# Attention heads in two 64-row halves, with score and max products of opposite halves interleaved

### What does this kernel compute?

```python
x = x + L0_attn(layernorm(x))              # 16 query heads of 8 features, one shared key and value head
x = x + L0_xattn(layernorm(x), ctx, ctx)   # 16 heads of 8 features, biases
x = x + L0_ffn(layernorm(x))               # 8 experts, the best 2 of each token
x = x + L1_attn(layernorm(x))              # 4 x 16 pairs attend across the batch, and a dynamic convolution
x = x + L1_xattn(layernorm(x), ctx)        # 16 heads, a relative bias on the logits
x = x + L1_ffn(layernorm(x))               # 8 experts, the nearest one of each token
# each attention:
scores = einsum('bhqd,bhkd->bhqk', q, k) / sqrt(8)
out = einsum('bhqk,bhkd->bhqd', softmax(scores), v).reshape(B, S, D) @ Wo
```

### What does the change do?

The stacks keep 8 heads in rows 0 to 63 and 8 in rows 64 to 127, where each head had all rows of its own; a max product reads 54 rows (96 before), a score product 56 (98 before). There are four stacks in place of three. At a head turn the four matmuls of a max and a score product are issued in turns, and the two products always lie in opposite halves. Small products move to the turns of the value quads, the output projection to a third pass behind, and the transposes of the output from the bank `miscA` to `miscB`. More warming matmuls stand before the first max product, the bias product of the second layer is made in a later pass, and some weights are loaded later. The expert front gets buffers of its own in place of a stack's. The diff, cut:

```diff
-ROWS_MAX = 96
-ROW_M = 96
-ROWS_ALL = 98
+ROWS_MAX = ROWS_QK + 6
+ROW_M = ROWS_MAX
+ROWS_ALL = ROW_M + 2
+HALF = 64
+HH = H // 2
-STACKS = 3
+STACKS = 4
-SCORES_LAG = 6
+SCORES_LAG = 7
 TICK = (
     (0, "negm", -1, 0),
     (0, "read_negm", -1, 0),
-    (1, "norm", 2, 0),
-    (2, "pv", -2, 2),
+    (0, "ont", -3, 0),
+    (0, "read_ont", -3, 0),
+    (0, "norm", 2, 0),
+    (0, "pv", -2, 1),
+    (3, "out", -3, 0),
+    (3, "read_out", -3, 0),
     (3, "xnt", 2, 0),
+    (3, "pv", -2, 2),
     (3, "load", 1, 0),
     (5, "read_xnt", 2, 0),
-    (7, "qk", 2, 0),
-    (7, "read_qk", 2, 0),
+    (8, "pv", -2, 3),
+    (8, "qk", 2, 0),
+    (8, "read_qk", 2, 0),
+    (8, "ot", -2, 0),
+    (8, "stat", 3, 0),
     (8, "weights", 0, 0),
     (12, "weights", 0, 1),
-    (13, "weights_in", 1, 0),
-    (7, "ot", -2, 0),
-    (7, "pv", -2, 3),
-    (9, "v", 2, 0),
-    (10, "fin", -2, 0),
-    (10, "read_fin", -2, 0),
-    (10, "stat", 3, 0),
-    (12, "read_v", 2, 0),
-    (12, "pv", -1, 0),
-    (12, "read_ont", -2, 0),
-    (13, "ont", -2, 0),
-    (15, "out", -2, 0),
-    (15, "pv", -1, 1),
-    (15, "read_out", -2, 0),
+    (13, "fin", -2, 0),
+    (13, "read_fin", -2, 0),
+    (13, "pv", -1, 0),
+    (13, "v", 2, 0),
+    (14, "read_v", 2, 0),
+    (14, "weights_in", 1, 0),
 )
-WARM_THIRD = 64
+WARM_THIRD = 44
+WARM_LOADS = 38
+def head_at(k):
+    return HH * (k % 2) + QUAD * (k // HH) + 2 * (k % QUAD // 2) + k // QUAD % 2
+def max_head_at(k):
+    return HH * (k % 2) + k // 2
+def rows_of(head, count):
+    return slice(HALF * (head // HH), HALF * (head // HH) + count)
...
-    for t in range(n + 2):
+    for t in range(n + 3):
         for h in range(H):
             m = H * (t - 1) + h - SCORES_LAG
             add("scores", m // H, m % H)
             add("max", t, h)
+            out.append(("heads", t, h))
...
-            eng.memset(rows, ONES_BF16).then_inc(done, 1)
+            eng.memset(stackK[i][:, :, :].rearrange("p h q -> p (h q)").bitcast(F32), ONES_BF16).then_inc(done, 1)
...
+            def max_half(m, c):
+                v, k = divmod(m, H)
+                h = max_head_at(k)
+                rows = rows_of(h, ROWS_MAX)
+                return pe.matmul(maxP[m % 2][:, c, :], stackQ[v % STACKS][rows, h % HH, c * P:(c + 1) * P],
+                                 stackK[v % STACKS][rows, keys_of(v, h), :], start=True, stop=True)
+            def scores_half(m, c):
+                v, k = divmod(m, H)
+                h = head_at(k)
+                rows = rows_of(h, ROWS_ALL)
+                return pe.matmul(scoresP[m % SBANKS][:, c, :], stackK[v % STACKS][rows, keys_of(v, h), c * P:(c + 1) * P],
+                                 stackQ[v % STACKS][rows, h % HH, :], start=True, stop=True)
...
                 if kind == "warm":
+                    if v == 1:
+                        pe.wait_ge(s_spill, 96)
...
+                elif kind == "heads":
+                    ahead = H * v + k if v < n else None
+                    behind = H * (v - 1) + k - SCORES_LAG
+                    if not 0 <= behind < H * n:
+                        behind = None
+                    if ahead is not None:
+                        if k < 2:
+                            pe.wait_ge(s_load[k], loaded(v))
+                        if ahead >= 2:
+                            pe.wait_ge(s_max, ahead - 1)
+                        max_half(ahead, 0)
+                    if behind is not None:
+                        if behind % H == 0:
+                            if ahead is not None:
+                                max_half(ahead, 1).then_inc(s_max_mm, 1)
+                            pe.wait_ge(s_mrows, 32 * (behind // H + 1))
+                        if behind >= SBANKS:
+                            pe.wait_ge(s_exp, behind - SBANKS + 1)
+                        scores_half(behind, 0)
+                    if ahead is not None and (behind is None or behind % H):
+                        max_half(ahead, 1).then_inc(s_max_mm, 1)
+                    if behind is not None:
+                        scores_half(behind, 1).then_inc(s_scores, 1)
```

More of the change, by code:

```diff
@@ L140 @@
 DRAIN = (
[L141 to L145, removed]
+    (0, 4, ("fstat", range(0, 6))),
+    (0, 4, ("froot", range(0, 1))),
+    (0, 12, ("fnorm", range(0, 6))),
+    (1, 4, ("fstat", range(6, 7))),
+    (1, 4, ("froot", range(1, 2))),
     (1, 0, ("fscale", range(0, 6))),
@@ L148, with group_at @@
     (1, 1, ("fcopy", range(0, 2))),
[L149 to L152, removed]
-)
+    (1, 4, ("fturn", range(2, 4))),
+    (1, 4, ("fcopy", range(2, 4))),
+    (1, 6, ("fturn", range(4, 6))),
+    (1, 6, ("fcopy", range(4, 6))),
+)
+BO_AT = 5
+LATE_WEIGHTS = (
+    (1, 9, "wo", 0),
+    (2, 9, "wo", 1),
+    (3, 9, "bv", 0),
+    (BO_AT, 1, "bvw", 0),
+    (BO_AT, 4, "bo", 0),
+)
+def head_at(k):
+    return HH * (k % 2) + QUAD * (k // HH) + 2 * (k % QUAD // 2) + k // QUAD % 2
+def group_at(k):
+    return 2 * (k % 2) + k % QUAD // 2
+def max_head_at(k):
+    return HH * (k % 2) + k // 2
+def rows_of(head, count):
+    return slice(HALF * (head // HH), HALF * (head // HH) + count)
 def attention_steps(n):
@@ L180, in attention_steps @@
     add("warm", 0, WARM_THIRD)
+    add("warm", 1, WARM_LOADS)
     for kind in ("load", "weights_in", "fload"):
         add(kind, 0)
-    for t in range(n + 2):
+    for t in range(n + 3):
         for h in range(H):
@@ L192, in attention_steps @@
             for at, kind, dv, k in TICK:
-                if at == h and (kind != "stat" or t + dv >= B):
+                if at + (t == 0 and kind == "norm") == h and (kind != "stat" or t + dv >= B):
                     add(kind, t + dv, k)
@@ L196, in attention_steps @@
                         add("root", t + dv)
+            for dt, at, kind, v in LATE_WEIGHTS:
+                if t == dt and at == h:
+                    out.append((kind, v, 0))
             for dt, at, (kind, units) in DRAIN:
@@ L270, in attention_phase @@
         s_w = sem("s_w")
+        s_wo = [sem(f"s_wo{i}") for i in range(len(layers))]
         s_bvw = sem("s_bvw")
@@ L312, in attention_phase, with keys_of, values_of, loaded @@
         SPLITS = WEIGHT_PIECES * E // n
-        n_w = sum(4 + (4 if i in biased else 0) for i in range(len(layers))) - 4
+        n_w = sum(3 + (2 if i in biased else 0) for i in range(len(layers))) - 3
         def layer(v):
             return layers[v // B]
-        def head_of(v, h):
+        def keys_of(v, h):
+            return 0 if layer(v)["mqa"] else h % HH
+        def values_of(v, h):
             return 0 if layer(v)["mqa"] else h
[L322 to L330, removed]
+        def loaded(v):
+            return 32 * (v + 1)
         def stats(v):
@@ L366, in _, with by_place @@
                 sp.dma_start(x_all[:, HALVES:TILES, :], x_dram[:, HALVES:TILES, :]).then_inc(s_x_in[1], 16)
-            for lay, w in zip(layers, W):
-                for k in ("wq", "wk", "wv", "wo"):
+            for i, (lay, w) in enumerate(zip(layers, W)):
+                for k in ("wq", "wk", "wv"):
                     sp.dma_start(w[k][:, :], lay[k]).then_inc(s_w0 if w is W[0] else s_w, 16)
                 if "bq" in w:
-                    for k in ("bq", "bk", "bv"):
+                    for k in ("bq", "bk"):
                         sp.dma_start(w[k][:, :], lay[k]).then_inc(s_w, 16)
-                    sp.dma_start(w["bo"][:, 0, :], lay["bo"].partition_broadcast(P)).then_inc(s_w, 16)
+                    sp.dma_start(w["bo"][:, 0, :], lay["bo"].partition_broadcast(P)).then_inc(s_wo[i], 16)
             if first_load:
                 sp.dma_start(ctxT[:, :], first_load["ctxT"]).then_inc(s_ctx, 16)
+            def by_place(i, k):
+                for at, src in ((0, 0), (1, 2), (2, 1), (3, 3)):
+                    sp.dma_start(W[i][k][32 * at:32 * at + 32, :], layers[i][k][32 * src:32 * src + 32, :]).then_inc(s_wo[i], 16)
             def load(v):
@@ L381, in load @@
                 elif first_load:
-                    sp.wait_ge(s_zeros, 2 * (v + 1))
+                    sp.wait_ge(s_zeros, v + 1)
+                    sp.wait_ge(s_kones if v < 2 else s_kones2, v % 2 + 1)
                 sp.wait_ge(s_spill, 96 * (v + 1))
                 for half in range(2):
-                    lo = half * H // 2
-                    sp.dma_start(stackQ[v % STACKS][0:ROWS_QK, lo:lo + H // 2, :],
-                                 scratch[v % 2, 0].rearrange("s (d h) q -> (s d) h q", h=H)[:, lo:lo + H // 2, :])\
+                    lo = half * HH
+                    at = half * HALF
+                    sp.dma_start(stackQ[v % STACKS][at:at + ROWS_QK, :, :],
+                                 scratch[v % 2, 0].rearrange("s (d h) q -> (s d) h q", h=H)[:, lo:lo + HH, :])\
                         .then_inc(s_load[half], 16)
[L389 to L396, removed]
+                    nk = 1 if layer(v)["mqa"] else HH
+                    sp.dma_start(stackK[v % STACKS][at:at + ROWS_QK, 0:nk, :],
```

(86 more changed lines are left out.)

36 lines of the change are left out of this document (14 added, 22 removed).

### What does the profiler show before the change?

One profiled execution on the slowest core, in us unless ns is written; L12 is line 12 of the kernel. 1 busy time (PEld: TensorE's weight loads), 2 busy tenths in 40 slices (PEclk: granted clock), 3 DMA queues, 4 the chain that ended last, 5 costly groups with the idle time before them and its releaser, 6 DMA issues. The chain is left out here.

```text
span 836.0 us, 16127 instructions
## 1 busy us (share of the span) xinstructions
PE 692.5 (83%) x5500; PEld 487.1 (58%) x5500; DVE 566.2 (68%) x1257; ACT 406.9 (49%) x848; POOL 419.5 (50%) x522
## 2 busy tenths in 40 slices
PE   7799999999999976999960866767799999777962
PEld 5356566656665565788850535666446665466752
DVE  5577687878888737454536878995477788735643
ACT  5347567767776701655531451101147677635530
POOL 6333433653651234777744439932353552434774
PEclk9579999999999968999985896979779999967986
DMA  6433323644642010111123100001565642010114
GB/s 183 116 91 98 105 86 90 148 103 105 149 107 40 3 51 9 52 55 52 53 76 85 23 2 1 1 0 48 135 157 125 141 118 60 2 51 20 52 55 122
DMA packets 73148, 62.05 MB, mean 74 GB/s; under 512 B 10058, under 2 KB 65034, under 8 KB 72906
## 3 DMA queue, kind: packets, MB, share of 16 engines
q1 hardware_dynamic: 69102, 52.90, 25.6%
q0 software_dynamic: 3968, 8.13, 3.1%
HBM read 34.39 MB, written 26.18 MB: 72 GB/s over the span
## 5 line engine op out<-in xcount | busy, mean ns | idle before, releaser
L624 DVE TENSOR_REDUCE self_cross_mx<-self_cross_maxP 128x2 f32<-128x512 f32 x256 | 163.2, 681 | 57.7 <-PE self_cross_maxP L716 56.8
L553 ACT ACTIVATE self_cross_prob<-self_cross_scoresP 128x512 f32<-128x512 f32 x256 | 139.6, 603 | 42.2 <-PE self_cross_scoresP L738 41.2
L716 PE MATMUL self_cross_maxP<-stackK,stackQ 96*128 96x256 bf16 x512 | 103.9, 287 | 7.2 <-DMA stackK<-part_scratch 3.7
L624 DVE TENSOR_REDUCE relative_mx<-relative_maxP 128x2 f32<-128x512 f32 x128 | 82.4, 684 | 33.7 <-PE relative_maxP L716 33.0
L738 PE MATMUL self_cross_scoresP<-stackQ,stackK 98*128 98x256 bf16 x512 | 97.9, 275 | 4.9 <-DMA stackQ<-self_cross_mparts 4.7
L553 ACT ACTIVATE relative_prob<-relative_scoresP 128x512 f32<-128x512 f32 x128 | 69.8, 599 | 25.5 <-PE relative_scoresP L738 24.9
L436 POOL TENSOR_TENSOR self_cross_parts<-self_cross_qk,self_cross_parts 128x512 bf16<-128x512 f32 x15 | 17.3, 1154 | 118.8 <-ACT self_cross_parts L523 56.6
L1301 POOL DMA_INDIRECT result_rows<-ffn_y,ffn_put x62 | 61.0, 984 | 22.1 <-issue 15.5
L1296 POOL DMA_INDIRECT stackQ<-token_rows,ffn_take x62 | 60.0, 968 | 23.5 <-issue 17.1
L753 PE MATMUL self_cross_outP<-self_cross_prob,Vp 128*32 128x256 f32 x1024 | 69.1, 388 | 1.2 <-ACT self_cross_prob L553 1.1
L1527 DVE TENSOR_TENSOR ffn_hlo<-ffn_hTP,ffn_hhi 128x512 fp32r<-128x512 f32 (+1 forms) x62 | 36.6, 590 | 46.4 <-ACT ffn_hhi L1384 46.4
(11 more groups left out here) (354 smaller groups left out, 1583.7 us busy)
## 6 DMA issues: line engine op xcount, KB each, us to landing
stackQ<-part_scratch SPq DMA_DIRECT2D x48, 192.0 KB, 3.3
part_scratch<-self_cross_parts SPq DMA_DIRECT2D x32, 192.0 KB, 2.4
stackK<-part_scratch SPq DMA_DIRECT2D x32, 192.0 KB, 4.8
part_scratch<-self_cross_parts SPq DMA_DIRECT2D x32, 128.0 KB, 2.3
self_cross_raw<-experts SPq DMA_DIRECT2D x8, 512.0 KB, 3.7
ffn_late<-result_rows SPq DMA_DIRECT2D x12, 256.0 KB, 4.0
part_scratch<-relative_parts SPq DMA_DIRECT2D x16, 192.0 KB, 3.0
relative_raw<-experts SPq DMA_DIRECT2D x8, 384.0 KB, 3.2
```

The source lines that it names most:

```text
L553: act.activation(prob[q % 2][:, m % QUAD, :, :].rearrange("p b c -> p (b c)"), scoresP[m % SBANKS][:, :, :].rearrange("p b c -> p (b c)"), ...
L624: dve.tensor_reduce(mx[v % 2][:, :, k:k + 1], maxP[m % 2][:, :, :], AX.X, ALU.max).then_inc(s_max, 1)
L716: ins = pe.matmul(maxP[m % 2][:, c, :], stackQ[v % STACKS][0:ROWS_MAX, k, c * P:(c + 1) * P], stackK[v % STACKS][0:ROWS_MAX, head_of(v, k) ...
```

### How long did it take before?

| | before |
|---|---|
| profiled execution | 837.76 us |
| its span | 836.0 us |
| PE busy | 692.5 us, 83% |
| DVE busy | 566.2 us, 68% |
| ACT busy | 406.9 us, 49% |
| POOL busy | 419.5 us, 50% |
| mean granted TensorE clock | 0.886 |

### What happened to the run time?

The kernel now needs 7.2% more time.

The changed kernel took 899.08 us (median of 4 runs, 893.42 to 906.95) against 834.89 us before (median of 4 runs): a ratio of 1.072, 95% interval 1.068 to 1.076. The run of 906.95 us, over 1.5% above the fastest of its kernel, counts as slow and is left out of the ratio. The profiled execution has a span of 896.0 us (836.0 before).

What follows compares the result with a forecast made beforehand. TensorE was taken to bound the attention passes at 15.5 us, VectorE afterwards at 13.9; 35 us from steady passes plus 4 from the first, less 2 given back, made 835 - 37 = 798 us, range 778 to 826.

Steps and rivals of the forecast that it cites:

- The overlap: TensorE in the attention passes: max and score products on opposite row halves share the array, so 7.0 us become about 3.6.
- The stalls behind the groups: VectorE, per attention pass: about 0.9 us idle behind groups of small products, where a group with a quad lasts up to 1.9.
- The clock: Steady attention passes: no clock loss was counted; about 22 of 24 passes at 1.6 us saved each give 35 us.
- Draining a phase: Phase ends and fills: fills, an extra drain tick and more waits give back about 2 us.
- The warm start: First attention pass, at a mean clock of 0.64 in 30 to 60 us before the change: should give about 4 us.
- The way to the other side: TensorE: halves do not overlap, or eight or more 0.2 us drains a pass add about 38 us: 873; slower 0.07.

### Why was the prediction wrong?

**The main cause.** The kernel became 64 us slower because the small products of TensorE were put into four groups of 1.5 to 2.2 us at the value quads, while only two banks hold max products. With the small products spread again, and the halves and their overlap kept, the kernel took 827.09 us in place of 899.08: the order of work cost 72 us, and in the spread order the rest of the change gained about 1.5% (ratio to the kernel before 0.985, 0.981 to 0.990). Of the 70.4 us between the traces of the two, about 40 are what the groups cost in a pass at full clock, about 19 the lower clock that came with them (both estimates from the passes), and about 10 lie in the drains at the end of each phase.

**The overlap: right.** The forecast said that products on opposite row halves share the array as the four column matmuls of a value quad do. They do: both products of a head turn take 0.23 us together, where they took 0.44. With the overlap taken away and the small products spread, the kernel took 867.65 us, so the overlap is worth 40.6 us there, its effect on the clock included. TensorE's busy time in a pass fell from 15.22 to 13.54 us, not to the forecast's 11. The forecast's terms made up only 14 of the 15.5 us of a pass, and it took the saving from those 14. A change between half rows and full rows, which it left out of its sum, costs up to 0.19 us; what else fills the busy time was not taken apart.

**The stalls behind the groups: the step that failed.** The forecast allowed 0.9 us of idle VectorE in a pass, reasoning that a group of 1.9 us outlasts two maxima only a little. In a pass at full clock VectorE idled 4.31 us of 16.69 (2.95 of 15.22 before the change), 1.11, 1.67 and 1.13 us behind three of the groups. Two full banks, 1.36 us of maxima, at a group's start were assumed, and groups of up to 1.9 us; the groups lasted up to 2.23. And TensorE, relieved, has to wait for VectorE to free a bank shortly before the group, so when the group starts VectorE is already at work on what is left, about 0.82 us at each of the three. TensorE's saved time thus became waiting in front of the groups, and could not be used inside them. The kernel before showed the price: behind its value quads with a query-key product and with an output projection VectorE idled 1.70 and 0.89 us. The sum did not use them. With the query-key product alone moved away from its value quad, VectorE's idle time behind it fell from 1.67 to 1.05 us and a pass at full clock from 16.69 to 16.08.

**The clock: a term left out.** The sum had the clock at 1.00 in all steady passes. With the groups TensorE waits (before one fall it was busy 1.48 of 2.34 us), and its granted clock fell from the upper level to half of it in six of the 13 passes between the third and the last maxima of the first phase: a pass took 17.22 us at 1.00, 19.77 at a mean of 0.91 and 20.97 at 0.84. With the products spread it stayed at 1.00 in the steady passes. With one group of the four broken up the kernel took 870.49 us; the passes gained 29.9 us, of which the shorter idle time explains about 11 and the higher clock the rest (an estimate from passes at full clock). With the groups kept and the overlap taken away, nine of the 13 passes fell below 1.00, so it is the grouping and not the relief of TensorE that goes with the fall. What made the clock fall at one group and not at another stays open.

**Draining a phase: far too small.** An allowance of 2 us stood for fills, the extra pass and waits. From the last maxima to the last value quad the two phases lost 9.8 and 6.2 us. In VectorE's queue the expert front's normalization (turn 12) now stands ahead of the division that ends a pass (turn 13; it was turn 10 before). VectorE waits 3.91 us for GpSimd and then works 3.26 us on that normalization, and a transpose that had been moved to the next pass stands in TensorE's queue and waits 3.69 us for the division. Behind the wait the granted clock is at half for 10.2 us. The lines show it for the second phase; the first has the same waits, of 3.92 and 3.61 us, and the same half clock from 325.0 to 335.2 us:

```profile
779.80 3.26 DVE L1046 TENSOR_SCALAR ffn_front_xn<-x_all,ffn_front_mv,ffn_front_rstd 128x128 f32<-128x128 f32 x12 [3.91 <-POOL ffn_front_rstd L84]
783.83 0.69 PE L831 MATMUL relative_miscB<-ident,relative_on 128*128 128x128 f32 x2 [3.69 <-DVE relative_on L683]
```

```profile
782.30:792.60 10.30, 8.77 (x53) 4.12 (x54) 6.69 (x24) 2.57 (x5) 2.78 (x9) 0.50 0.00 0
```

With the products spread, which puts that division ahead of the front, the first phase drained in 18.1 us. The second still took 24.4, with a wait of 3.82 us for the front itself, so the cause there is not shown.

**The warm start: the number came, the reason did not.** It was put at 4 us, for a first pass that runs at a higher clock than the mean of 0.64 between 30 and 60 us. The first pass's maxima did come at 39.2 us in place of 43.1. But the clock in that stretch fell to 0.50:

```profile
30.00:60.00 30.00, 24.93 (x133) 9.70 (x132) 20.17 (x36) 8.76 (x18) 11.36 (x10) 0.50 0.37 107
```

The two passes behind lasted 37.57 us in place of 30.62, so the 4 us were lost again; where they came from was not measured.

**The way to the other side: half named.** Slower was expected only if the halves did not overlap or the changes between row modes cost too much. The halves do overlap. The changes cost something, up to 0.19 us; the forecast had put 0.2 us on one without a row for it, so that it came close is luck. But spreading the products makes more of these changes, and with them spread the kernel was the fastest. The order in which TensorE is shared was not held against the forecast.

### What carries over to other kernels?

When an engine that feeds two others through a few banks is made faster, its order of work matters more and not less: the longest stretch without a product for the next engine must be shorter than what that engine still has in its banks, counted from the moment the feeder was last let in and not from full banks. A TensorE that waits behind such groups can lose its clock in turn (six of 13 passes here), so the low-clock passes are to be looked for beside the idle times, and a loss is to be read in passes at full clock and at a lower clock apart. Before bunching small operations to save mode changes, find in the old trace the places where they already stand in a bunch, and read the wait behind each.

### What did the runs show of the hardware?

Row halves overlap without visible loss: the pairs start together and a turn of four matmuls takes 0.23 us, against 0.44 us on full rows.

With spread products, a pass of the first phase's second layer took 15.78 us against 14.42 in the second phase, and VectorE was busy 13.98 against 12.28 us. Part of it is the normalization of x, whose two instructions took 1.69 us together where they take 0.58 elsewhere, while GpSimd was cutting expert weights (194.39 to 196.77 us):

```profile
195.17 1.69 DVE L642 TENSOR_SCALAR self_cross_xn<-x_all,self_cross_mv,self_cross_rstd 128x128 f32<-128x128 f32 x2
```

The Trainium skill, "SBUF — State Buffer", section "Terms", says that VectorE and GpSimd arbitrate for a shared pair of ports, and that the loser blocks while the other's whole instruction lasts. The 1.1 us agree with that, for GpSimd's second instruction there lasted 1.26 us (195.51 to 196.77), but no run here moved the GpSimd work to show it.
